# Graph attention with residual and layer norm: two products of the entity sum moved in TensorE's order, two filler products added

### What is the reference?

```python
# x: 4096 x 64, adj: 4096 x 4096, entity_embs: 4096 x 64
Wh = x @ W
We = entity_embs @ W
scores = (Wh @ a1)[:, None] + (We @ a2)[None, :]
e = jnp.where(scores > 0, scores, 0.2 * scores)
e = jnp.where(adj > 0, e, -9e15)
attention = softmax(e, axis=1)
out = layernorm(x + elu(attention @ entity_embs + x))
```

### What does the change do?

The third entity sum goes from ahead of the product that spreads `end` to behind `top`. The fourth goes from between `count_levels(0)` and the first level rows to behind `s1p`. Two fillers (bf16, 128x512, into a bank not in use yet) are put between `count_all(0)` and `count_levels(0)`. The computation and the transfers are the same.

```diff
-ENT_AT = -2
+ENT_AT = -1
...
 WARM = 4
+FILL = 2
...
             add_entities(0)
             add_entities(1)
-            add_entities(2)
             pe.wait_ge(end_made, 1)
             pe.wait_ge(ident_bf_made, 1)
             nc.tensor.matmul(lev[:, 0:P], end[:, 0:1].to_broadcast([P, P]), ident_bf[:, :], start=True, stop=True).then_inc(end_spread, 1)
             pe.wait_ge(wa_col_made, 1)
             pe.wait_ge(xt_loaded, 16)
             nc.tensor.matmul(top[:, :], wa_col[:, 0:1].to_broadcast([F, P]), xt[:, :], start=True, stop=False, skip_group_check=True)
+            add_entities(2)
...
             count_all(0)
+            warm(FILL)
             count_levels(0)
-            entities_at(-2)
             for n in range(2):
                 first_level_row(n)
             nc.tensor.matmul(s1p[:, :], wa_col[:, 0:1].to_broadcast([F, P]), xt[:, :], start=True, stop=True).then_inc(s1p_mm, 1)
             entities_at(-1)
```

### Where does the old version spend its time?

The page is one execution under the profiler, slowest core; times in us unless marked ns, Lnnn a source line. Parts: engine busy times, 40 slices in busy tenths (PEclk is TensorE's granted clock), DMA queues, the critical chain, the costliest instruction groups (busy, mean ns, idle before and its releaser), DMA issues.

```text
span 67.8 us, 898 instructions; the slowest of 8 cores (66.1 to 67.8 us)
## 1 busy us (share of the span) xinstructions
PE 56.2 (83%) x220; PEld 21.1 (31%) x220; DVE 52.8 (78%) x125; ACT 44.4 (66%) x116; POOL 32.6 (48%) x39
## 2 busy tenths in 40 slices
PE   2949997649995999999999799998999999993000
PEld 1232422114431344234433153332234235561000
DVE  3054887672188997998999994899999999979850
ACT  3400381463385997999995979738959999915220
POOL 5009970000000006999996990079999990222200
PEclk9999999985699999999999999999999999999995
DMA  0798999999999999999912000000000000000001
GB/s 0 138 193 167 221 158 155 155 157 160 177 167 164 155 172 169 169 172 167 164 34 77 0 0 0 0 0 0 0 5 0 0 0 0 0 0 0 26 13 44
DMA packets 2469, 5.72 MB, mean 84 GB/s; under 512 B 352, under 2 KB 1120, under 8 KB 2464
## 3 DMA queue, kind: packets, MB, share of 16 engines
q0 software_dynamic: 1152, 4.19, 39.5%
q1 hardware_dynamic: 1168, 1.34, 9.1%
q10 hardware_dynamic: 144, 0.13, 0.7%
HBM read 9.73 MB, written 0.13 MB: 146 GB/s over the span
## 4 chain that ended last, share of the span: by engine, by line
PE 32%; DVE 19%; DMA 18%; issue 13%; POOL 7%; ACT 6%; SPq 1%; DVEq 0%; POOLq 0%; ACTq 0%
PE numer L798 16%; DMA adj<-adj_t 13%; POOL m_wall L311 7%; PE numer L819 6%; DMA ent<-ent_rows 5%; DVE m_wall L399 5%; DVE z L490 5%; PE absent L753 4%; ACT prob L651 3%; PE turned L702 3%; DVE wall L356 2%; DVE m_row L367 1%; DVE m_row L375 1%; DVE m_wall L381 1%; SPq L279 1%
## 5 line engine op out<-in xcount | busy, mean ns | idle before, releaser
L311 POOL TENSOR_TENSOR m_wall<-m_row,wall 128x512 bf16<-128x512 bf16 x20 | 25.1, 1288 | 20.6 <-DVE m_row L375 16.4
L798 PE MATMUL numer<-prob,ent 128*65 128x512 f32 x52 | 24.9, 600 | 0.5 <-ACT prob L651 0.5
L651 ACT ACTIVATE prob<-z,s_bias 128x512 f32<-128x512 f32 x26 | 18.0, 718 | 3.7 <-DVE z L490 3.7
L490 DVE SCALAR_TENSOR_TENSOR z<-s1p,s_kink,m_wall 128x512 f32<-128x512 f32 x26 | 18.5, 741 | 1.1 <-POOL m_wall L311 1.0
L579 ACT ACTIVATE thermo<-steps_row,s_next 128x128 bf16<-128x128 bf16 x30 | 9.9, 391 | 2.3 <-DVE s_next L436 2.3
L798 PEld LDWEIGHTS numer<-prob,ent 128*65 128x65 f32 x52 | 6.2, 137 | 11.0 <-ACT prob L651 6.4
L753 PE MATMUL absent<-wall,thermo 128*128 128x512 bf16 x32 | 8.8, 406 | 0.9 <-DVE wall L356 0.9
L702 PE MATMUL turned<-ent,ones 128*128 128x512 f32 x8 | 7.7, 1096 | 1.0 <-DMA ent<-ent_rows 1.0
L356 DVE TENSOR_SCALAR wall<-adj 128x2048 bf16<-128x2048 bf16 x8 | 5.8, 729 | 2.2 <-DMA adj<-adj_t 2.2
L301 POOL DMA_DIRECT2D adj<-adj_t x8 | 4.4, 596 | 3.6 <-DMA ent<-ent_rows 3.6
L342 DVE TENSOR_TENSOR ent_wa<-ent,aux 128x256 f32<-128x256 f32 (+3 forms) x5 | 2.9, 582 | 3.8 <-PE aux L709 2.1
(11 more groups left out here) (110 smaller groups left out, 58.4 us busy)
## 6 DMA issues: line engine op xcount, KB each, us to landing
adj<-adj_t POOLq DMA_DIRECT2D x8, 512.0 KB, 17.3
ent<-ent_rows SPq DMA_DIRECT2D x1, 325.0 KB, 5.8
ent<-ent_rows SPq DMA_DIRECT2D x1, 260.0 KB, 5.1
ent<-ent_rows SPq DMA_DIRECT2D x1, 195.0 KB, 6.9
ent<-ent_rows ACTq DMA_DIRECT2D x1, 130.0 KB, 2.2
ent<-ent_rows SPq DMA_DIRECT2D x1, 130.0 KB, 3.6
xt<-x_t SPq DMA_DIRECT2D x1, 128.0 KB, 6.9
xr<-x_rows SPq DMA_DIRECT2D x1, 128.0 KB, 2.0
```

The source lines that it names most:

```text
L311: nc.gpsimd.tensor_tensor(m_wall[:, t % YR, :], m_row[:, g % 2, :], tile_of(wall, t), ALU.add).then_inc(m_wall_by_pool, 1)
L490: nc.vector.scalar_tensor_tensor(out=z[:, t % ZR, :], in0=s1p[:, :], scalar=s2_kink[:, t:t + 1], in1=m_wall[:, t % YR, :], op0=ALU.max, op ...
L651: nc.scalar.activation(prob[:, t, :], z[:, t % ZR, :], ACT.Exp, bias=s2_bias[:, t:t + 1]).then_inc(prob_made, 1)
L798: mm = nc.tensor.matmul(numer[g % 2][0:FE, :], ent[:, t, :], prob[:, t, :], start=t == START[g], stop=t == START[g + 1] - 1, skip_group_ch ...
```

### How long did it take before?

| | before |
|---|---|
| time, median of 3 runs | 71.09 us (70.85 to 71.24) |
| the profiled execution's own time | 70.36 us |
| its span on the slowest core (core 7) | 67.8 us |
| spans of the 8 cores | 66.1 to 67.8 us |
| TensorE busy | 56.2 us (83%) |
| VectorE busy | 52.8 us (78%) |
| ScalarE busy | 44.4 us (66%) |
| GpSimd busy | 32.6 us (48%) |
| entity sum, 8 passes of 128x512 f32 | 7.7 us, 1096 ns each |

### Did it help?

The edit cost 0.95% of the run time.

The changed kernel is slower: 71.52 us median of 20 runs (71.01 to 72.29), beside 71.02 us for the kernel before in the same runs (70.10 to 71.82). The ratio is 1.0095, 95% interval 1.0062 to 1.0128. On another chip it was 1.0068 (1.0031 to 1.0106). The forecast was 70.3 us. A ratio compares only a kernel's faster runs (none over 1.5% above its fastest, neither die lagging), so it can rest on few of them, and where it does the median of all its runs stands beside it.

A forecast was written before the change was run, and what follows sets the result against it. The prediction took the serial chain ahead of the loop, from first masks to first maximum, as the bound. 1.1 us gained less 0.3 lost gives 0.8: 71.09 becomes 70.3 us, range 69.6 to 71.1.

The forecast's parts named there:

- The fourth sum's way out of the chain: Between first counts and first level row: removing the fourth entity sum's 1.71 us starts the level row about 1.1 us earlier.
- The third sum and the fillers: Between `top` and first counts: third sum 0.92 us at full clock, fillers delay counts up to 0.7; net loss 0.3 us.
- a fuller TensorE brings the clock back: Ahead of the first counts: more TensorE work restores full clock sooner, counts then taking about 0.9 us instead of 1.76.
- The slower case that the forecast named: Idle ahead of the spread drops the clock through third sum, fillers, counts, ending 1 us later: 71.6 us; slower chance 0.11.
- the delay of the second group that it added: Part of the 71.6 us slower case: the fourth sum behind `s1p` delays the second group; no separate size given.
- That the fourth sum behind `s1p` costs little: Behind `s1p`: the sum delays the second group's counts, but their result is wanted later, so little cost; no figure given.
- The cap by the second masks: At the first maximum: second masks wait for transfer until 16.53, end at 17.22, limiting the gain to 1.5 us.

### Why the forecast of 70.3 us was wrong

**The main cause.** TensorE ran the first entity sums at the 1.2 GHz level on every traced core and rose to 2.4 GHz later. The third entity sum, which the change took out of the idle time ahead of the spread of `end`, was the work on which, on part of the cores, the rise hung. In six traced executions with a product at that place all 48 cores had risen by 12.3 us. In the four without one, 12 of 32 cores rose only at 16.5 us or later, four of them in the changed kernel. On those four, the slowest core among them, `top`, the third sum, the fillers and in part the counts ran at half rate (on a second chip on five, one of which had risen and fallen again). From the start of `top` to the start of the counts such a core took 4.83 us (11.85 to 16.68) and a core at full rate 2.54 us. The slowest core sets the time. Its first level row began at 18.89 us instead of 17.81, and its span grew by 1.0 us.

With a stand-in product put back at the old place of the third sum, its result thrown away, `top` took 1.12 us on seven of eight cores, in both executions traced. The first level row began at 15.8 to 16.4 us on thirteen of those sixteen cores, where in the changed kernel seven of eight began at 17.0 to 18.9. The median span of a core was 67.1 us instead of 68.5: more work, less time, core by core. For the kernel's own time the evidence is weaker. Two of seven runs took 70.3 and 70.5 us (ratio to the kernel before 0.9874, 0.9784 to 0.9964), but the median of all seven is 71.68 us, beside 71.76 for the changed kernel on that chip. A core can also rise and fall again before `top`: the slowest core of the traced run rose at 8.56 and fell at 11.98 us, and took 69.6 us. The stand-in doesn't prevent that, and one such core is enough to set the time.

**The fourth sum's way out of the chain: gain nearly as forecast, in the changed kernel.** The forecast said that the level row needn't wait for the 1.71 us of the fourth sum and comes 1.1 us sooner after the counts. In the slowest core before, the counts ended at 16.30 and the level row began at 17.81, 1.5 us; after, 18.28 and 18.89, 0.6 us. So 0.9 us left the chain. The forecast had 1.1 because it read the level row's start as 18.01 us, the end of a step of the chain; the timeline has it at 17.81. What the forecast didn't see is that this sum also kept TensorE busy while ScalarE worked out the signs. Moved alone, it made the kernel 1.8% slower (ratio 1.0178, 1.0014 to 1.0342): the clock, low since the counts, stayed at half up to 22.9 to 25.9 us, and the stretch from the level row to the end grew from 50 to 52.3 to 53.1 us. With two fillers in the 0.63 us gap that the sum had left, the order otherwise the same, the ratio was 0.9971 (0.9898 to 1.0045; three of twelve runs, and by the median of all twelve the kernel was 0.5% slower than before), and the clock was at full by 18.2 us on seven of eight cores.

**The third sum and the fillers: the step that failed.** The forecast took 0.3 us as the net loss of putting them ahead of the counts. On the slowest core after, the counts ended at 18.28 us instead of 16.30: 2.0 us. About 0.4 of it is a later spread (11.63 instead of 11.22 us). The rest is `top` at 2.0 us instead of 1.1, the third sum at 2.0 us instead of the 0.92 that the forecast gave it at full rate, and fillers at 0.8 us. Together they no longer fit into the 2.0 us in which TensorE had waited for the masks (12.52 to 14.54 us). The forecast had read "a fuller TensorE brings the clock back" and looked at the stretch behind the spread only, where TensorE is indeed fuller. In the 2.2 us ahead of the spread the change makes it emptier. On the one core that rose in time and stayed up, the forecast holds and more: the spread came at 10.59 us, the level row at 14.95, and the span was 65.0 us. A core of the kernel before with its spread at 10.55 us had the level row at 16.30 and a span of 66.1 us.

**The slower case that the forecast named.** It said that a longer idle stretch ahead of the spread may drop the clock earlier and leave it at half through third sum, fillers and counts, 71.6 us, and gave a slower kernel a chance of 0.11. The stretch and the work that it slows were seen rightly. The way into it was so on three cores, which fell at 11.7 to 13.0 us instead of 12.7 to 15.4. On the slowest core and three more the clock didn't drop earlier; it had never risen. That 71.52 us came so near 71.6 is in part luck: the case had the counts end 1 us later, and they ended 2.0 us later, while the delay of the second group that it added didn't come. The rows that the forecast rested on gave the cores' clock only from 16.5 us on. It didn't ask at which level TensorE had been ahead of the spread, where the slowest core took 1.9 us for the third sum and 1.12 us for `top`, and so rose only in between.

**The second group and the rest.** That the fourth sum behind `s1p` costs little was right at full clock: span less level-row start is 49.9 to 50.1 us on all eight cores of the changed kernel, 49.8 to 50.7 before. At half clock it was wrong: with the fourth sum alone moved, `s1p`, the sum and the counts behind it took from 17.42 to 23.03 us on one core and held up the first weighted sums. The cap by the second masks was real and bites harder than computed, since their transfer may be later: on one core of the stand-in kernel the level row began at 16.22 us, but VectorE waited for the transfer until 17.66 and made the first maximum at 18.27.

**What the single moves add up to.** The third sum moved alone changed nothing measurable (ratio 1.0007, 0.9961 to 1.0054), though it slowed `top` on three cores; without the fillers the counts could begin at 14.2 to 15.4 us. So the missing product costs time only together with what the change put ahead of the counts, and how the 0.7 to 0.95% divides between them was not measured. Why three slow cores there and five in the changed kernel, whose start is the same up to `top`, isn't settled; one execution of each was traced, and the share may vary. The changed kernel without the fillers came out at 1.0198 (0.9847 to 1.0548). The interval is wide, but its four runs took 72.5 to 73.5 us, and twelve of the changed kernel 71.5 to 72.2, on another chip with the same time for the kernel before. Fillers ahead of the counts and the fourth sum moved, with the third sum in its old place, gave 1.0112 (1.0016 to 1.0209; two of six runs), with two cores at half up to 22.8 us: fillers at that place help some cores and not all.

The page "TensorE: Matmul & The Clock Gate" of the Trainium skill, section "What's actually happening", says that the throttled state is the default and that activity releases it. By that rule the traces agree: the first entity sums ran at half rate on every traced core, and two fillers in the gap had seven of eight cores at full rate by 18.2 us. Its section "Seeing it yourself" warns that the clock's trace events have been unreliable and should be cross-checked. The cross-check here, against the durations of known products, shows the clock column at 1.00 beside passes that took twice their time, ahead of a core's first record; the records themselves fit the durations on the cores shown.

### What carries over to other kernels?

A matmul in idle time isn't free to move: it may be what holds TensorE's clock up for the serial work behind it. Before taking one away, look at what the engine does in the stretch that it leaves, and try a filler of like length there. Where fillers sit matters: with the fourth sum moved, two of them ahead of the counts gave 1.0112, and two in the gap behind the counts 0.9971 (medians of all runs 72.54 and 72.03 us). On eight cores the question isn't whether the median core gains, but how many cores fall into the slow level, since the slowest sets the time.

### What did the runs show of the hardware that was not expected?

- The granted clock of the profile can be 1.00 where TensorE runs at half rate. Core 3 after showed 1.00 from 11.8 to 16.5 us while `top` took 2.07 us (1.12 at full rate) and two-pass weight loads 0.50 us. Its mean clock was 0.977 and its span 68.8 us; core 7, at 0.952, took 66.9 us. The mean granted clock can't rank such cores; the duration of a known matmul can.
- A stretch at half rate can outlast a TensorE that looks busy in the windows: with the fourth sum alone moved, it was 4.00 of 4.00 us busy from 18 to 22 us on one core at a clock of 0.50.
- The same program had `top` at half rate on some cores and at full rate on others of one execution (four and a partial one of eight, then five and a partial one of eight on another chip).
- Two passes of one f32 product decided whether a core rose early: with them in place 48 of 48 traced cores had risen by 12.3 us, without them 20 of 32.
